# A fused transformer-like stack on one core: weights folded on the chip, fewer narrow matmuls, reordered attention copies

## The chip, the cores and the metric

One core of one Trainium2 chip runs the whole program. The metric is device time in microseconds of one execution. Matmuls run on TensorE (PE in the profile, PEld its weight loads); VectorE is DVE, ScalarE is ACT, GpSimd is POOL, and SyncE (SP) issues most DMAs. TensorE's clock is granted at one of two levels, 1.2 or 2.4 GHz; the profile gives the granted share (0.5 or 1.0).

## What is computed

`x` is 32 sequences x 32 tokens x 512. Four residual layers follow each other, and each is a "cond" and an "ffn":

```python
x = x + L0_ffn(L0_cond(x))   # long convolution with a kernel built from (log_dt, C, A); then W_up + one LoRA expert of 4
x = x + L1_ffn(L1_cond(x))   # W[condition] mixes the 32 tokens; H = y W^T + b, z = y A, softmax gates over 8 LiMEs
x = x + L2_ffn(L2_cond(x))   # (y B[id]^T) A[id]^T for one adapter of 8; router, top 2 of 8 LoRA experts + W_base + b
x = x + L3_ffn(L3_cond(x))   # paged attention, 32 query and 8 key heads, 512 cached + 32 new keys; top 16 of 64 experts

def L2_cond(x, A, B, ids):  return einsum('bnr,bor->bno', einsum('bni,bri->bnr', x, B[ids]), A[ids])
def L2_ffn(y):              # logits = y W_router^T, w = top-2 softmax, base = y W_base^T + b
    return base + 2 * einsum('ter,eor,te->to', einsum('td,erd->ter', y, lora_A), lora_B, w)
def L1_ffn(y):              # anchors are the odd tokens; every pair of tokens shares the anchor's gates
    H = y W^T + b; z = y A  # gates from H[:, anchors, :8] and z[:, anchors] . LiMEs
    return H + ((z * p_mix) Bmat) / 2
```

## The kernel before

The 1024 tokens are 8 tiles of 128. The program is a row of phases with a barrier between them, each written out by hand: every engine has its own instruction list, and semaphores order them. `Link` chains instructions of one engine by a semaphore. Most phases handle two tiles (`s` = 0, 1) per iteration; `ends_peeled` and `peeled` write the first (and last) iteration out and loop over the rest.

- **Convolution** (`s4_phase`): builds the kernel, writes it to memory, reads it back as Toeplitz matrices (`toep`, 16 loads, L346 and L351), multiplies head by head (L510); DVE keeps each head (L486), and between heads makes the rotary tables, which POOL stores in one 2 MB DMA (L219).
- **Mixing** (`mix_phase`): per tile `gate_and_up` (L643: 12 products of 36 columns, each fp32 product written as three with high and low parts; L647: 12 of 512 columns), gates on DVE (L741 to L746), a transposition and a product with `lb0` (L691, L696, 32 rows), the token mixer (L657), `ranks` (L670, L673: two sets of four fp32 products, 40 and 32 columns; for the first DVE writes `y1d`, every token replaced by its anchor, L755), `hidden` (L682, 12 products). ACT copies `w1t` to a high part (L715) once `w1_in` has counted five loads.
- **Routing** (`route_phase`): gates of layer 1 for all tiles on DVE, then per tile: `ranks` and `delta` (L922, L927), `turn_x2` (L933), `adapt` (L940), adapter mask (L1146), `widen` (L947, back to 512 columns, `y2T`, then its high and low parts), router products (L957), `base` (L964, 12 products of 512 columns), `gates` on DVE per tile (L1157 to L1171), `lora` (L974), the sum (L1182) and its transposition.
- **Projection, attention, output**, twice, for half the heads each. In attention a batch has 4 units of scores (L1580, L1582), transpositions (L1592) and values (L1610), one fresh-value product (L1618); DVE does `smin` (L1703), scaling, a copy of queries in (`fetch`, L1683) and of results out (`out`, L1735); ACT does exp (L1666) and a copy (L1655). SP reads 13 page numbers from a table into registers and issues 13 page loads a batch (`load_pages`, L1464 and L1468), then one load of new values (`vn`, L1531).
- **Experts** (`expert_phase`), last.

Of the kernel before, what the change touches and what calls it, by code (L numbers as in the profile page):

```python
# [17 lines left out]
P = 128  # L18
# [38 lines left out]
               ("invf", HD // 2), ("sinsign", HD), ("iota512", CL), ("experts", E3), ("eps", 1), ("prow", 1)]  # L57
# [7 lines left out]
def constants():  # L65
# [27 lines left out]
    put("prow", p[:, None])  # L93
    put("experts", np.arange(E3)[None])
# [70 lines left out]
class Rotary:  # L165
# [27 lines left out]
    def indices(self, pool, const_in):  # L193
# [24 lines left out]
        pool.wait_ge(self.tab_ready, 8)  # L218
        pool.dma_start(k.dram["ropetab"], self.tab[:].rearrange("p j t d -> p (j t d)")).then_inc(self.tab_out, 16)  # L219
        pool.wait_ge(self.tab_out, 16)  # L220
# [45 lines left out]

def s4_phase(k):
# [40 lines left out]
    yps = ctx.enter_context(nc.psum_tensor("yps", [P, BANKS, 512], F32))  # L308
    const_in, s4_in, u_in, zero_made, zero_out = (k.sem(n) for n in ("const_in", "s4_in", "u_in", "zero_made", "zero_out"))
# [14 lines left out]
    with nc.Block() as block:  # L324
# [64 lines left out]
        def _(dve):  # L389
# [86 lines left out]
            for name in ("wup", "gzw"):  # L476
                link(dve.tensor_copy(k.high[name][:], k.early[name][:]))
                link(TT(k.low[name][:], k.early[name][:], k.high[name][:].bitcast(F32), ALU.subtract))
# [17 lines left out]
        def _(pe):  # L496
            for j in range(2):
# [4 lines left out]
                last.then_inc(kern_done, 1)  # L502
            pe.wait_ge(lead_made, 1)
# [39 lines left out]
def mix_phase(k):  # L543
# [7 lines left out]
    lb0, bias0 = k.early["lb0"], k.early["bias0"]  # L551
    (wuph, gzh), (wupl, gzl) = ((x["wup"], x["gzw"]) for x in (k.high, k.low))
# [4 lines left out]
    a1w = sb("a1w", [P, KC, R1])  # L557
# [10 lines left out]
    zm = sb("zm", [P, 2, E0 * R0])  # L568
    zmT = sb("zmT", [E0 * R0, 2, P])
# [5 lines left out]
    y1d = sb("y1d", [P, 2, KC, P])  # L575
# [5 lines left out]
    w1_in, x_in = k.sem("w1_in"), k.sem("x_in")  # L581
    bd_ready, ys_ready, proj0_done, zm_ready, zmT_done, zmT_kept, base0_done = (
        k.sem(n) for n in ("bd_ready", "ys_ready", "proj0_done", "zm_ready", "zmT_done", "zmT_kept",
                           "base0_done"))
    x1_ready, y1T_done, y1T_kept, y1d_kept, x1b_ready, h_done, hx_kept, mix_steps = (
        k.sem(n) for n in ("x1_ready", "y1T_done", "y1T_kept", "y1d_kept", "x1b_ready", "h_done", "hx_kept",
# [5 lines left out]
    with nc.Block() as block:  # L592
        @block.sync
        def _(sp):
            sp.dma_start(xtok[:], dram["xtok"]).then_inc(x_in, 16)
            for dst, src in ((w1t, "w1t"), (a1h, "a1h"), (a1w, "a1w"), (b1, "b1"), (lime, "lime")):
                sp.dma_start(dst[:], dram[src]).then_inc(w1_in, 16)

        @block.gpsimd
        def _(pool):  # L600
# [11 lines left out]
            def body(it, first, last):  # L612
# [8 lines left out]
                for s in S2:  # L621
                    at = it * 2 + s + 1
                    pool.wait_ge(x1_ready, at)
                    if first:
                        pool.wait_ge(w1_in, 80)
                    else:
                        pool.wait_ge(hx_kept, at - 2)
# [4 lines left out]
        def _(pe):  # L632
            def gate_and_up(it, s, round):

                at = it * 2 + s + 1
                pe.wait_ge(ys_ready, at)
                if round >= 1:
                    pe.wait_ge(x1_ready, at - 2)
                if round >= 2:
                    pe.wait_ge(hx_kept, at - 4)  # L640
                for c in range(KC):
                    for n, (y, w) in enumerate(((ysh, gzh), (ysh, gzl), (ysl, gzh))):
                        pe.matmul(ps[:, s, 0:NGZ], y[:, s, c, :], w[:, c, :], start=(c == 0 and n == 0),  # L643
                                  stop=(c == KC - 1 and n == 2))
# [5 lines left out]
            def mixed(it, s, first):  # L650
# [4 lines left out]
                mixer = bd[:].rearrange("p t b d -> p (t b d)")[:, bass.ds((it * 2 + s) * P, P)]  # L655
# [5 lines left out]
            def ranks(it, s, first, last):  # L661

                at = it * 2 + s + 1
                if first:
                    pe.wait_ge(w1_in, 80)
                if not last:
                    pe.wait_ge(zm_ready, at + 2)
                pe.wait_ge(y1d_kept, at)
                for c in range(KC):
                    pe.matmul(ps[:, s, 192:192 + NH1], y1d[:, s, c, :], a1h[:, c, :], start=(c == 0), stop=(c == KC - 1))  # L670
# [1543 lines left out]
```

## Time and profile before

| | us |
|---|---|
| median of 3 runs | 1600.04 |
| runs | 1594.94, 1600.04, 1600.81 |
| profiled execution | 1594.71 |
| its span, first to last instruction | 1592.3 |
| mean granted clock | 0.968 |

Stages of the profiled execution, by the first and last product of each: convolution to 72, mixing 72 to 180, routing 180 to 272, projection to 433, attention to 779, output to 876, projection to 1031, attention to 1375, output to 1471, experts to 1592.
### The profile page before, as it was taken

The numbers are of one execution on the slowest core, as the hardware profiler recorded it, in microseconds if no ns is written. First come the engines' busy times: TensorE is split into PE (matmuls) and PEld (weight loads), VectorE is DVE, ScalarE is ACT, GpSimd is POOL, SyncE is SP. The second block draws the span as 40 slices with busy tenths as digits, with TensorE's granted clock in tenths as the row PEclk, the third lists the DMA queues.
The fourth block names the chain that finished last, engine by engine and source line by source line (L and its number), as shares of the span: only waits on it lengthen the run. The fifth ranks groups of instructions, "written<-read, shape, count | busy, mean of one in ns | idle before, by whom it ended". The sixth has DMA issues, their size and how long they took to land. (4 is left out here: it accounts for less than half of the span.)

```text
span 1592.3 us, 30561 instructions
## 1 busy us (share of the span) xinstructions
PE 1478.0 (93%) x8307; PEld 1222.2 (77%) x8307; DVE 996.2 (63%) x2583; ACT 651.0 (41%) x1810; POOL 748.2 (47%) x861
## 2 busy tenths in 40 slices
PE   2899699999899999999899999899999999899998
PEld 2778476888678888888787888678888888787777
DVE  7544555377567777777544378567777777545443
ACT  1011222466544555555311466545555555312211
POOL 6041232266566766766520266676676666200300
PEclk9888799999999999999999999999999999999999
DMA  5710212400077777777421500077777777411201
GB/s 166 265 40 0 105 37 69 133 33 29 23 205 199 208 209 207 209 207 206 138 54 35 150 30 31 24 213 202 207 208 203 211 209 207 139 46 33 90 27 40
DMA packets 190487, 200.87 MB, mean 126 GB/s; under 512 B 26499, under 2 KB 150563, under 8 KB 189156
## 3 DMA queue, kind: packets, MB, share of 16 engines
q1 hardware_dynamic: 163412, 118.31, 24.6%
q0 software_dynamic: 27024, 81.95, 18.4%
q8 instruction: 24, 0.39, 0.1%
q14 instruction: 27, 0.22, 0.0%
HBM read 189.59 MB, written 10.57 MB: 126 GB/s over the span
## 5 line engine op out<-in xcount | busy, mean ns | idle before, releaser
L1558 POOL DMA_INDIRECT vb<-in_vrows,vidx x256 | 247.8, 968 | 120.0 <-issue 69.2
L1703 DVE CUSTOM_DVE_ANT_0 smin<-sps,mask 128x576 f32<-128x576 f32 x256 | 193.7, 756 | 156.4 <-PE sps L1582 136.7
L1610 PE MATMUL ops<-pT,vb 128*128 128x128 f32 x2048 | 271.2, 276 | 0.0
L1655 ACT COPY pT<-tps 128x512 f32<-128x512 f32 x256 | 149.8, 585 | 291.9 <-PE tps L1592 266.2
L1445 POOL TENSOR_TENSOR qc<-qc,qs 128x256 f32<-128x256 f32 x160 | 158.6, 1010 | 226.8 <-DVE qs L1425 226.7
L1610 PEld LDWEIGHTS ops<-pT,vb 128*128 128x128 f32 x2048 | 249.6, 193 | 0.0
L1553 POOL DMA_INDIRECT kq<-in_kpages,kidx x186 | 187.9, 1010 | 87.9 <-POOL vidx L1546 50.1
L1666 ACT ACTIVATE pm<-smin,low 128x544 f32<-128x544 f32 x256 | 191.9, 750 | 33.8 <-DVE low L1703 33.1
L1580 PE MATMUL sps<-kq 128*128 128x288 f32 x512 | 174.6, 423 | 12.5 <-DMA kq<-in_kpages 7.6
L1592 PE MATMUL tps<-cst,pm 128*128 128x128 f32 x1024 | 157.2, 276 | 6.7 <-DVE pm L1723 5.6
L1311 PE MATMUL pq<-wh,x3h 128*128 128x512 f32 x384 | 158.7, 413 | 4.1 <-PEq L152 4.1
L1592 PEld LDWEIGHTS tps<-cst,pm 128*128 128x128 f32 x1024 | 123.0, 141 | 48.3 <-DVE pm L1723 28.7
L1582 PE MATMUL sps<-kq 128*128 128x256 f32 x512 | 155.1, 385 | 0.0
L1311 PE MATMUL pq<-wh,x3l 128*128 128x512 f32 x384 | 152.7, 398 | 0.0
L1311 PE MATMUL pq<-wl,x3h 128*128 128x512 f32 x384 | 152.3, 397 | 0.0
L1723 DVE TENSOR_SCALAR pm<-pm,rv 128x512 f32<-128x512 f32 x256 | 125.8, 491 | 0.0
L1580 PEld LDWEIGHTS sps<-kq 128*128 128x128 f32 x512 | 84.4, 195 | 48.8 <-issue 42.8
L1582 PEld LDWEIGHTS sps<-kq 128*128 128x128 f32 x512 | 99.5, 194 | 28.0
L1377 ACT ACTIVATE kq<-pq 128x128 f32<-128x128 f32 x320 | 84.0, 277 | 85.6 <-PE pq L1311 85.6
L1854 PE MATMUL acc<-woh,ohi 128*128 128x512 f32 x256 | 101.7, 397 | 8.0 <-DVE olo L1824 8.0
L1854 PE MATMUL acc<-woh,olo 128*128 128x512 f32 x256 | 101.4, 396 | 0.0
L1854 PE MATMUL acc<-wol,ohi 128*128 128x512 f32 x256 | 101.2, 395 | 0.0
(342 smaller groups left out, 2611.4 us busy)
## 6 DMA issues: line engine op xcount, KB each, us to landing
kq<-in_kpages SPq DMA_DIRECT2D x832, 64.0 KB
kq<-in_wqkv SPq DMA_DIRECT2D x48, 256.0 KB, 3.3
toep<-scratch_kpad SPq DMA_DIRECT2D x16, 512.0 KB, 4.6
worw<-in_wo SPq DMA_DIRECT2D x28, 256.0 KB, 2.7
rtab<-scratch_ropetab SPq DMA_DIRECT2D x2, 2048.0 KB, 10.7
scratch_vnew<-qc SPq DMA_DIRECT2D x64, 64.0 KB, 1.8
vn<-scratch_vnew SPq DMA_DIRECT2D x64, 64.0 KB
vb<-in_vrows,vidx POOLq DMA_INDIRECT x256
```

The costliest lines, as they stand in the source:

```text
L1311: last = pe.matmul(pq[:, t % 4, :], x[:, c, t * P:(t + 1) * P], w[:, slot, c, :], start=(i == 0), stop=(i == 3 * KC - 1))
L1445: half = pool.tensor_tensor(cos_part[:, :, o], cos_part[:, :, o], sin_part[:, :, 1 - o], ALU.add)
L1553: pool.indirect_dma_start(kb[s][:, j].rearrange("p h t -> p (h t)"), None, krows, bass.IndirectOffsetOnAxis(kidx[:, s, j:j + 1], 0)).then_ ...
L1558: pool.indirect_dma_start(vb[:, s, c, :], None, vrows, bass.IndirectOffsetOnAxis(vidx[:, s, c:c + 1], 0)).then_inc(v_in[s], 16)
L1580: pe.matmul(sps[:, us, 0, 0:CA].rearrange("p (j t) -> p j t", t=PS), q, kb[s][:, 0:CUT, h, :], start=True, stop=True)
L1582: pe.matmul(sps[:, us, 1, 0:CB].rearrange("p (j t) -> p j t", t=PS), q, kb[s][:, CUT:, h, :], start=True, stop=True).then_inc(qk_done, 1)
L1592: last = pe.transpose(tps[:, 0, c * P:(c + 1) * P], pm[:, us, c * P:(c + 1) * P], k.c("ident"))
L1610: last = pe.matmul(ops[:, s, h * P:(h + 1) * P], vb[:, s, c, h * HD:(h + 1) * HD], pT[:, us, c * P:(c + 1) * P], start=(h == 0 and c == 0) ...
L1655: act.copy(pT[:, us, :], tps[:, 0, :]).then_inc(pT_kept, 1)
L1666: act.activation(pm[:, m % 4, :], sm[:, us, 0:KL], ACT.Exp, bias=low[:, us:us + 1], scale=-1.0, accum_out=rs[:, us:us + 1]).then_inc(exp_d ...
L1703: dve.tensor_tensor_reduce(out=sm[:, us, :].rearrange("p (j n) -> p j n", j=2), in0=sps[:, us, :, 0:CA], in1=mask[:].rearrange("p (j n) -> ...
L1854: last = pe.matmul(acc[:, t, :], o[:, s, cols], w[:, s, :], start=(first and j == 0), stop=(last_head and j == 2))
```

## The change

Five kinds of edit.

1. Mixing: the gate product is four plain fp32 products (`gate`), issued ahead of `up`; `lb0` is split into three stacked parts on the chip, so its product is one rounded product of 96 rows; `y1d` and one of the two sets in `ranks` go, and one 40-column product with a constant 0/1 matrix `anchor` replaces them, from a copy `zc` that ACT makes. The loop is written out.
2. Routing: `A` of the adapters is multiplied with `W_base` and with the router's weights once (`fold`), so that `widen`, the copies of `y2T` and their split go; `base` is one fp32 product and the router another. The gates of two tiles share one chain of instructions.
3. Attention: the page numbers are read ahead of the wait for a free buffer; `vn` moves behind the next batch's page loads; `fetch` and `out` move from DVE to ACT.
4. Rotary tables are stored in four DMAs as they are ready.
5. `keep_going` adds products whose result nobody reads, at six places where TensorE waits.

```diff
+        for j in range(4):
+            pool.wait_ge(self.tab_ready, 2 * j + 2)
+            pool.dma_start(k.dram["ropetab"][:, j * TILES * HD:(j + 1) * TILES * HD], ...)
...
+def keep_going(k, pe, bank, n):
+    for _ in range(n):
+        pe.matmul(bank, k.c("ident"), k.c("iota512"), start=True, stop=True)
...
 (convolution, after the kernel's products)
+            keep_going(k, pe, idle[:], 4)
 (mixing)
-            for dst, src in ((w1t, "w1t"), (a1h, "a1h"), (a1w, "a1w"), (b1, "b1"), (lime, "lime")):
+            for dst, src in ((w1t, "w1t"), (a1h, "a1h"), (b1, "b1"), (lime, "lime")):
+            def gate(it, s):
                 for c in range(KC):
-                    for n, (y, w) in enumerate(((ysh, gzh), (ysh, gzl), (ysl, gzh))):
+                    last = pe.matmul(ps[:, s, 0:NGZ], k.y0T[:, c, t * P:(t + 1) * P], gzw[:, c, :], ...)
+                last.then_inc(gate_done, 1)
...
                 for c in range(KC):
-                    pe.matmul(ps[:, s, 192:192 + NH1], y1d[:, s, c, :], a1h[:, c, :], ...)
-                pe.wait_ge(y1T_kept, at)
-                for c in range(KC):
-                    pe.matmul(ps[:, s, 256:256 + R1], y1T[:, s, c, :], a1w[:, c, :], ...)
+                    z = pe.matmul(ps[:, s, 256:256 + NH1], y1T[:, s, c, :], a1h[:, c, :], ...)
+                z.then_inc(z_done, 1)
...
 (end of hidden)
+                pe.wait_ge(z_kept, it * 2 + s + 1)
+                pe.matmul(ps[:, s, 192:192 + NH1], k.c("anchor"), zc[:, s, :], ...).then_inc(anchor_done, 1)
...
             for s in S2:
-                gate_and_up(0, s, 0)
-            ends_peeled(pe, TILES // 2, body)
+                gate(0, s)
+            for s in S2:
+                up(0, s)
+            keep_going(k, pe, pt[:, 0, :], 2)
+            for it in range(TILES // 2):
+                body(it, it == 0, it == TILES // 2 - 1)
...
 (gates of mixing on DVE)
+                link(dve.tensor_copy(zp[:, s, 0:2 * ZR]..., bc(zm[:, s, :], 1, 2)))
+                dve.tensor_tensor(zp[:, s, 2 * ZR:], zm[:, s, :], zp[:, s, 0:ZR].bitcast(F32), ALU.subtract)...
...
 (routing)
+            keep_going(k, pe, pb[:, 1, :], 4)
+            pe.wait_ge(fold_in, 48)
+            for c in range(KC):
+                pe.matmul(pb[:, 0, :], a2T[:, c, :], w2t[:, c, :], start=(c == 0), stop=(c == KC - 1))
+            for c in range(KC):
+                fold = pe.matmul(pb[:, 1, 0:NRH], a2T[:, c, :], rw2[:, c, :], ...)
...
-            def widen(it, s):
...
+            def route(it, s):
                 pe.wait_ge(bxm_ready, it * 2 + s + 1)
+                pe.matmul(ps[:, s, 256:256 + NRH], bxm[:, s, :], low_rank[:], start=True, stop=True)...
+            def base(it, s):
+                pe.matmul(pb[:, s, :], bxm[:, s, :], low_base[:], start=True, stop=False)
...
-                base(it, 0, first)
+                for s in S2: route(it, s)
+                for s in S2: base(it, s)
...
 (end of projection)
-            for r in (R - 3, R - 2, R - 1):
-                turn(r % TILES, r)
+            turn(TILES - 3, R - 3)
+            pe.wait_ge(parts_ready, R - 3)
+            keep_going(k, pe, pq[:, 0, :], 3)
+            turn(TILES - 2, R - 2)
+            keep_going(k, pe, pq[:, 0, :], 2)
+            turn(TILES - 1, R - 1)
...
 (attention, SP)
-                    if not first:
-                        sp.wait_ge(qk_done, (b - 1) * HH)
                     if not (first and s == 0):
-                        load_pages(k, sp, hh, b, kq[s], k_in[s])
-                    if not first:
-                        sp.wait_ge(fresh_done, b - 1)
-                    sp.dma_start(vn[:, s, :], ...)
+                        pages = read_pages(k, b)
+                        if not first:
+                            sp.wait_ge(qk_done, (b - 1) * HH)
+                        load_pages(k, sp, hh, pages, kq[s], k_in[s])
+                        if not first:
+                            sp.wait_ge(fresh_done, b - 1)
+                        new_values(b - 1, 1 - s)
...
 (attention, TensorE before its first wait)
+            keep_going(k, pe, sps[:, 0, 0, :], 2)
 (attention, ACT instead of DVE)
+                    if m % HH == 1 and not (last and s == 1):
+                        fetch(i * 2 + s + 1, 1 - s)
+                    if m % HH == 3 and not (first and m < HH):
+                        out(j * 2 + 1 - s, 1 - s)
```

## Rows read from the trace of the kernel before

**Rows 1.** The page, busy time and share of the span of each engine.

```profile
PE 1478.0 (93%) x8307; PEld 1222.2 (77%) x8307; DVE 996.2 (63%) x2583; ACT 651.0 (41%) x1810; POOL 748.2 (47%) x861
```

**Rows 2.** Stretches by stage: length, busy PE PEld DVE ACT POOL, clock, DMA share, GB/s.

```profile
72.40:180.00 107.60, 99.01 (x504) 81.47 (x504) 46.86 (x124) 13.36 (x30) 26.36 (x24) 0.87 0.09 35
180.00:272.00 92.00, 77.69 (x403) 57.28 (x403) 57.03 (x197) 27.50 (x63) 33.84 (x28) 0.89 0.24 80
433.00:779.00 346.00, 334.62 (x2148) 280.70 (x2148) 254.18 (x770) 178.68 (x385) 232.24 (x288) 0.98 0.71 199
```

**Rows 3.** Timeline, convolution: start, us, engine, line, instruction [idle before, releaser].

```profile
58.44 0.65 POOL L219 DMA_DIRECT2D scratch_ropetab<-tab  x1 [22.52 <-DVE tab L259]
68.61 2.68 PE L510 MATMUL yps<-xr,toep 128*128 x16 [4.08 <-DMA toep<-scratch_kpad]
```

**Rows 4.** Timeline of PE, one iteration of mixing at full clock.

```profile
101.35 0.27 PE L643 MATMUL ps<-gzw_high,ysh 128*128 128x36 f32 x1
...
102.69 0.47 PE L647 MATMUL pb<-wup_high,ysh 128*128 128x512 f32 x1
...
105.54 0.98 PE L670 MATMUL ps<-a1h,y1d 128*128 128x40 f32 x8
106.36 1.06 PE L673 MATMUL ps<-a1w,y1T 128*128 128x32 f32 x8
107.25 0.48 PE L682 MATMUL ph<-w1h,y1h 128*128 128x512 f32 x1
...
114.94 1.98 PE L696 MATMUL pb<-lb,zmT 32*128 32x512 f32 x4
```

**Rows 5.** Timeline of ACT and PE, start of mixing.

```profile
86.37 2.18 ACT L715 CAST w1h<-w1t 128x512 fp32r<-128x512 f32 x4 [12.57 <-DMA lime<-in_lime]
...
88.76 2.27 PE L696 MATMUL pb<-lb,zmT 32*128 32x512 f32 x4 [0.68 <-ACT zmT L720]
```

**Rows 6.** A stretch of mixing at the lower clock, columns as in Rows 2.

```profile
117.60:124.50 6.90, 6.90 (x27) 6.32 (x28) 3.67 (x8) 1.07 (x2) 2.49 (x2) 0.51 0.00 0
```

**Rows 7.** Timeline of PE, routing: its start and one steady iteration.

```profile
190.42 0.59 PE L922 MATMUL pt<-cst,zs 128*32 128x128 f32 x2 [8.28 <-DVE zs L1133]
...
236.82 1.05 PE L947 MATMUL ph<-bxm,a 128*128 128x128 f32 x8
...
240.69 1.09 PE L957 MATMUL ps<-rw,y2T 128*128 128x136 f32 x8
244.40 0.38 PE L922 MATMUL pt<-cst,zs 128*32 128x128 f32 x2
...
258.72 1.09 PE L957 MATMUL ps<-rw,y2T 128*128 128x136 f32 x8
```

**Rows 8.** Timeline of DVE, routing: first and last of one tile's 14 gate instructions.

```profile
203.73 0.15 DVE L1157 COPY l<-ps 128x8 f32<-128x8 f32 x1
...
206.41 0.29 DVE L1171 TENSOR_TENSOR hw<-ps,em 128x128 f32<-128x128 f32 x1
```

**Rows 9.** Timeline of DVE and ACT, attention.

```profile
596.54 0.68 DVE L1735 COPY qkT<-ops 128x512 f32 x1
...
597.91 0.59 ACT L1655 COPY pT<-tps 128x512 f32<-128x512 f32 x1 [1.15 <-PE tps L1592]
...
599.43 0.49 DVE L1683 COPY kq<-qkT 128x640 f32 x1
...
```

**Rows 10.** Timeline of SP, attention: new values, then the next batch's page loads.

```profile
604.90 0.33 SPq L1531 DMA_DIRECT2D vn<-scratch_vnew  x1
608.24 6.54 SPq L1468 DMA_DIRECT2D kq<-in_kpages  x13
614.99 0.33 SPq L1531 DMA_DIRECT2D vn<-scratch_vnew  x1
...
709.35 0.33 SPq L1531 DMA_DIRECT2D vn<-scratch_vnew  x1
712.95 6.54 SPq L1468 DMA_DIRECT2D kq<-in_kpages  x13
```

More of the change, by code:

```diff
@@ L475, in _ @@
             dve.wait_ge(early_in, 16 * len(k.early))
[L476 to L478 removed]
+            wup, lb0, mid = k.early["wup"], k.early["lb0"], slice(E0 * R0, 2 * E0 * R0)
+            link(dve.tensor_copy(k.wup_high[:], wup[:]))
+            link(TT(k.wup_low[:], wup[:], k.wup_high[:].bitcast(F32), ALU.subtract))
+            link(dve.tensor_copy(k.lb0[:], lb0[:]))
+            link(TT(k.lb0[mid, :], lb0[mid, :], k.lb0[mid, :].bitcast(F32), ALU.subtract))
             heads = iter(range(NS))
@@ L550, in mix_phase @@
     xtok = sb("xtok", [P, TILES, D])
-    lb0, bias0 = k.early["lb0"], k.early["bias0"]
-    (wuph, gzh), (wupl, gzl) = ((x["wup"], x["gzw"]) for x in (k.high, k.low))
+    gzw, bias0 = k.early["gzw"], k.early["bias0"]
+    wuph, wupl, lb0 = k.wup_high, k.wup_low, k.lb0
+    ZR = E0 * R0
     w1t = sb("w1t", [P, KC, D])
@@ L699, in body @@
                     if not last:
-                        gate_and_up(it + 1, s, 1 if first else 2)
+                        gate(it + 1, s)
+                        up(it + 1, s)
                 ranks(it, 0, first, last)
@@ L719, in body @@
                     act.wait_ge(zmT_done, it * 2 + s + 1)
-                    act.copy(zmT[:, s, :], pt[0:E0 * R0, s, 0:P]).then_inc(zmT_kept, 1)
+                    act.copy(zmT[:, s, :], pt[0:3 * ZR, s, 0:P]).then_inc(zmT_kept, 1)
                 for s in S2:
@@ L724, in body @@
                     act.copy(y1h[:, s].rearrange("p c t -> p (c t)"), pt[:, s, :]).then_inc(y1h_kept, 1)
+                for s in S2:
+                    act.wait_ge(z_done, it * 2 + s + 1)
+                    act.copy(zc[:, s, :], ps[:, s, 256:256 + NH1]).then_inc(z_kept, 1)
             peeled(act, TILES // 2, body)
@@ L895, in _ @@
         def _(pool):
-            pool.wait_ge(w2_in, 64)
-            for c in range(KC):
-                pool.wait_ge(w2h_ready, c + 1)
-                pool.tensor_tensor(w2l[:, c, :], w2t[:, c, :], w2h[:, c, :].bitcast(F32), ALU.subtract).then_inc(w2l_ready, 1)
+            pool.wait_ge(w2_in, 32)
             for t in range(TILES):
@@ L1655, in keep, with fetch, out, body @@
                 act.copy(pT[:, us, :], tps[:, 0, :]).then_inc(pT_kept, 1)
-            def body(i, first):
+            def fetch(b, s):
+                if not isinstance(b, int) or b >= 2:
+                    act.wait_ge(qk_done, (b - 1) * HH)
+                act.copy(kq[s][:, NPP * HH:, :], k.qkT[:, bass.ds(b, 1)].rearrange("p o h n -> p (o h) n")).then_inc(kq_ready, 1)
+            def out(b, s):
+                act.wait_ge(fresh_done, b + 1)
+                act.copy(k.qkT[:, bass.ds(b, 1), HH:, :].rearrange("p o g n -> p (o g n)"), ops[:, s, :]).then_inc(o_kept, 1)
+            fetch(0, 0)
+            def body(i, first, last):
                 for m in range(NU):
                     us, u = m % 2, i * NU + m
+                    s, j = m // HH, i if m >= HH else i - 1
                     if not (first and m < 2):
@@ L1677, in _, with body @@
             dve.wait_ge(blank_done, 1)
-            def fetch(b, s):
-                if not isinstance(b, int) or b >= 2:
-                    dve.wait_ge(qk_done, (b - 1) * HH)
-                dve.tensor_copy(kq[s][:, NPP * HH:, :], k.qkT[:, bass.ds(b, 1)].rearrange("p o h n -> p (o h) n"))\
-                    .then_inc(kq_ready, 1)
-            fetch(0, 0)
-            def body(i, first, last):
+            def body(i, first):
                 for m in range(NU):
@@ L1690, in body @@
                     u, b = i * NU + m, i * 2 + s
-                    if h == 1 and not (last and s == 1):
-                        fetch(b + 1, 1 - s)
                     if h == 0:
@@ L1710, in body @@
                         keep_fresh(j * 2 + 1 - m // HH)
-                    if m % HH == 3 and not (first and m < HH):
-                        out(j * 2 + 1 - m // HH, 1 - m // HH)
             def scale(m, u, u_batch):
```

322 lines of the change are left out of this document (151 added, 171 removed).

## The prediction

> **What bounds the kernel now.** The page comes first: TensorE is busy for 93% of the span and every other engine for under two thirds [rows 1]. What is left to ask is where PE's time is work that the change removes, and where PE waits. The chain of waits reaches back only through the last stage, so I went by stages: the windows give PE's busy time for each [rows 2]. In mixing PE is busy for 99.01 of 107.60 us at a mean granted clock of 0.87, in routing for 77.69 of 92.00 at 0.89, in one half of attention for 334.62 of 346.00 at 0.98. Then I read PE's timeline in the stages that the change touches, and in attention the queue of SP, which issues the loads that PE's scores need. The profiled execution is 1594.71 us, 2.4 more than its span and 5.3 under the median of the runs, 1600.04. The sum is made against 1594.71. As both executions nearer 1600 are of the same program, a measured median may lie up to 6 above my figure; the range carries that.
>
> **Convolution.** The 2 MB store of rotary tables goes out at 58.44 and PE then waits 4.08 us for its last Toeplitz load at 68.61 [rows 3]. Four earlier stores move bytes away from that load, but into a stretch where the same loads are also under way, so most of the wait may only move. Bounds 0 and −4.1; I take **−1.5**, nearer to "moved". The products of `keep_going` there stand in a wait and cost nothing.
>
> **Mixing**, per tile at full clock. The gate's products run from 101.35 to 102.69, 1.34 us; four plain fp32 products of about the same width took 0.82 (105.54 to 106.36) [rows 4]: −0.52. The two sets in `ranks` take 1.71 (105.54 to 107.25) [rows 4]; one set of four (0.85) and the anchor product (0.2, a quarter of a set) stay: −0.65. The product with `lb0` takes 1.98 for two tiles, 0.99 each [rows 4]; `up` runs twelve rounded products of the same 512 columns in 2.85 (102.69 to 105.54), 0.24 each: −0.75. Sum −1.92, times 8 = −15.4. Two corrections. The second `lb0` product covered DVE's addition that `mixed` waits for; with 0.75 less of cover some 0.55 shows, once per pair: 4 × 0.55 = +2.2. And from 117.60 to 124.50 the clock is at 1.2 GHz although PE is busy for all of the 6.90 us [rows 6]. That comes right after the 32-row products at 114.94 [rows 4]; at half clock it holds 3.45 us of loss, and with 96 rows in their place I count half of that regained: −1.7. Mixing: **−15**, from −12 (no clock back) to −19 (all of it, and no wait).
>
> At its start the gates come first, and DVE's longer gate chain (two more small operations a tile) is early. It wins little: the `zmT` copy stands on ACT behind `w1h`, whose first copy waits 12.57 us for `lime` and starts at 86.37, and PE starts `lb0` at 88.76 [rows 5]. One load fewer ahead is 0 to −0.5; I take 0. The `keep_going` there lies in that wait. ACT's new copy `zc` is covered by `hidden`, twelve products (some 2.9 us by `up`), as the anchor product stands behind them.
>
> **Routing.** One iteration takes 258.72 − 240.69 = 18.03 us [rows 7]. For each tile the router and `base` hold PE from 240.69 to 244.40, 3.71, and `widen` (eight products, 1.05 in the row with its drain) about 0.9 [rows 7]: 9.2 us go. What comes, per tile, is one fp32 product of 512 columns (about 1.0, as `lb0` in [rows 4]) and one router product (a quarter of 1.09 [rows 7], 0.27): 2.5 per iteration. That leaves PE 11.3. Then DVE is next: one tile's 14 gate instructions took 203.73 to 206.70, 2.97 us [rows 8]; the shared chain is nearly as long but comes once (I take 3.4), with two additions of delta, two of base, two picks and two low parts behind it, each of which waits for PE or ACT at least once. That makes about 12, so an iteration of 12 to 14; I take 13. Three iterations at −5 and the last at −3: −18. The prologue is a wait of 8.28 for `zs` [rows 7]. `fold` goes into it, eight fp32 products at up to 5 us at the low clock, and the first `ranks` queue behind it and its three loads (+2 to +5), while the first `widen` and the copies of `w2t` go from the path (−3) and the clock may stay up (−2). Net −1, ±4. Routing: **−19**, from −8 to −24. POOL's and ACT's split of `w2t` goes; it is off the path.
>
> **Attention.** SP is the queue to read [rows 10]. Its 13 page loads take 6.54 us of issue; the load of new values follows, and the next batch's first page load comes 3.34 after that load began in the fastest case (604.90 to 608.24) and 3.60 in the usual one (709.35 to 712.95). From 604.90 to 614.99 a batch takes 10.09, and nearly all of it is SP's own work: issue and the reading of 13 registers. Reading the table ahead of the wait doesn't shorten the reading. It can remove only what was waiting, and the two cases differ by 3.60 − 3.34 = 0.26. The wait shows in every other batch, 16 in each half: 32 × 0.26 = −8; the first load of new values now leaves behind page loads, −0.5 a half. **−9.** The bounds are 0, and all of PE's idle time, 346.00 − 334.62 = 11.38 a half [rows 2], −22.8. I stay near the SP rows, since no row shows SP at rest. The load of new values is now behind 13 page loads, and the next batch's table read is behind the wait for `fresh_done`; the values are wanted a batch later, so this is hidden.
>
> `fetch` (0.49) and `out` (0.68) [rows 9] leave DVE for ACT. DVE is busy for 254.18 of 346 and ACT for 178.68 [rows 2]: 32 × 1.2 = 38 us change sides. That would end small waits of PE on DVE, but SP sets the pace. On ACT a copy of 512 columns took 0.59 and stood after 1.15 us without work [rows 9], so one copy fits in each such gap. I take 0; the price if they don't fit is the slow rival below. By the Trainium skill (ScalarE: Activation LUTs, section What ACT_TABLE_LOAD costs) an instruction with immediate scale and bias takes 186 ns and 0.833 ns a column, an estimate of 0.61 for 512 columns; the 0.59 row agrees, and the sum is the same by either.
>
> **Edges.** `keep_going` at the end of projection and before attention stands in waits: 0, from −0.5 to +1 a place.
>
> **Sum:** −1.5 − 15 − 19 − 9 = −44.5; 1594.7 − 44.5 = 1550. With a unit for medians above the profiled time: **1551**. Own range of this case 1538 to 1563.
>
> **The rivals.**
> 1. *Thin work loses the clock in routing.* With PE busy for 11.3 of 13 us in an iteration, each piece between waits is shorter than now, and stretches fall to 1.2 GHz; at that clock 11.3 us of PE work is 22.6, over the 18.03 of before (18 to 23 if a part of it is mere latency). For it: the clock is at 0.89 in routing even now [rows 2], and it was down in mixing with PE never idle [rows 6]. Against: `keep_going` at the head and fp32 products instead of waits. If it holds for all four iterations, routing gives nothing and some 2 of mixing's gain go too: 1551 + 19 + 2 = about 1571. The Trainium skill (TensorE: Matmul & The Clock Gate, section HAM oscillation — how this bites in real kernels) tells of bursts parted by waits, each of which starts at the low clock again; by that rule, too, the time would be 1571. The trace agrees in part: its low stretch in mixing has no wait in it [rows 6].
> 2. *Attention gives nothing:* reading moved, SP just as full. For it: [rows 10]. 1551 + 9 = 1560.
> 3. *Attention gives all:* if the reading overlaps SP's waits in full, PE sets the pace: 1551 − 22.8 + 9 = 1537. Against: SP would have to be idle 0.36 a batch, and shows it only in every other one.
> 4. *Slower: ACT's order.* ACT runs its list in order. If `fetch` or `out` waits there for PE (`qk_done`, `fresh_done`), the exp behind it is late, then DVE's scaling, then PE's transposition. Up to 1.3 us a batch in 64 batches, +83; the change is lost from 45/64 = 0.7 us a batch. For it: the copy waits 0.49 to 0.68 plus a semaphore. Against: ACT is only half busy [rows 2] and sits 1.15 before a copy [rows 9]. 1597 to 1635.
> 5. *The parts don't act as they say* (the split store and dummies change nothing, mixing gives back half to its waits): 1565.
>
> **How the numbers follow.** Forecast 0.56, rival 1 0.17, rival 2 0.12, rival 3 0.06, rival 4 0.06, rival 5 0.03. The range takes the forecast's own and rivals 1, 2, 3 and 5 with the bounds of routing: **1528 to 1585**. A measurement of this kernel can tell about 0.5%, 8 us, from no change. Slower by more: rival 4 in most of its span, 0.04. Within: its lower end and rival 1 with a bad attention, 0.04. Faster: 0.92.
>
> **What would show it.** In the windows, mixing 93 us instead of 107.6 and routing 73 instead of 92. On PE's timeline, an iteration of routing of 13; a granted clock near 0.5 there would be rival 1. On SP, always 3.3 from new values' place to page loads and batches of 10.1 to 10.3; batches of 10.4 are rival 2. On ACT, rows for `fetch` and `out` of 0.5 to 0.7; PE idle behind ACT in attention would be rival 4. In convolution, the wait for `toep` under 4.08. I am wrong if DVE's chain makes routing's iteration 15 or more, or if the attention halves differ from 341 by more than 5.

## The result, and the profile after

The changed kernel takes 1557.94 us (median of 4 runs, 1554.41 to 1559.91) against 1600.42 for the kernel before in the same comparison; ratio 0.9732, interval 0.9694 to 0.9770. The forecast was 1551, the range 1528 to 1585. The profiled execution took 1554.41 us, 40.3 less than the profiled one of before (1594.71). Where these went, counted from the last product of one stage to the last product of the next:

| stage | before, us | after, us | measured | forecast |
|---|---|---|---|---|
| convolution | 71.3 | 68.8 | −2.5 | −1.5 |
| mixing | 106.4 | 88.2 | −18.2 | −15 |
| routing | 93.3 | 75.6 | −17.7 | −19 |
| projection, both | 319.7 | 319.1 | −0.6 | 0 |
| attention, both halves | 691.0 | 691.1 | +0.1 | −9 |
| output, both, and experts | 306.8 | 305.6 | −1.2 | 0 |

So the sum of the forecast, −44.5, was near the measured −40 in part by luck: attention gave nothing where 9 were forecast, and mixing gave 3 more. The stretches of the changed kernel that answer to [rows 2], with the same columns (length, busy PE PEld DVE ACT POOL, clock, DMA share, GB/s), mixing, routing and the first attention:

```profile
69.50:159.00 89.50, 77.98 (x420) 65.53 (x420) 40.08 (x132) 14.82 (x38) 27.46 (x24) 0.94 0.11 41
159.00:234.00 75.00, 59.84 (x235) 34.65 (x235) 46.64 (x149) 15.43 (x41) 25.03 (x24) 0.86 0.28 98
396.00:742.00 346.00, 329.65 (x2152) 281.00 (x2150) 227.11 (x704) 214.03 (x450) 230.65 (x287) 1.00 0.71 199
```

In mixing PE has 21 us less to do and a better clock (0.94 for 0.87). In routing it has 18 us less at a slightly worse clock. In attention the copies have changed sides (DVE 254 to 227, ACT 179 to 214), PE's busy time fell by 5, and the length did not move.

**Mixing.** PE's timeline, the rows that answer to [rows 4] and [rows 5], and one more mixer product to measure a pair of tiles by:

```profile
84.74 1.22 PE L715 MATMUL pb<-lb_parts,zmT 96*128 96x512 f32 x2 [5.03 <-ACT zmT L744]
...
95.86 0.98 PE L656 MATMUL ps<-gzw,y0T 128*128 128x36 f32 x8
...
99.55 0.98 PE L690 MATMUL ps<-a1h,y1T 128*128 128x40 f32 x8
100.36 0.48 PE L700 MATMUL ph<-w1h,y1h 128*128 128x512 f32 x1
...
103.20 0.31 PE L703 MATMUL ps<-zc,cst 128*128 128x40 f32 x2
103.34 1.06 PE L690 MATMUL ps<-a1h,y1T 128*128 128x40 f32 x8
...
107.38 0.71 PE L715 MATMUL pb<-lb_parts,zmT 96*128 96x512 f32 x2
108.87 1.16 PE L677 MATMUL pt<-bd,x 128*128 128x128 f32 x8 [0.78 <-DVE x L811]
...
127.43 1.16 PE L677 MATMUL pt<-bd,x 128*128 128x128 f32 x8 [0.74 <-DVE x L811]
```

The same mixer product of before, in its second and third pair:

```profile
117.53 2.00 PE L657 MATMUL pt<-bd,x 128*128 x8 [0.61 <-DVE x L786]
...
142.56 1.15 PE L657 MATMUL pt<-bd,x 128*128 x8 [0.34 <-DVE x L786]
```

A pair takes 18.56 us (108.87 to 127.43). Before it took 25.03, of which nearly all of the 6.90 us of [rows 6] were at half clock, 3.45 lost: 21.6 at full clock. The work saved is thus 3.0 a pair, against 2 × 1.92 − 0.55 = 3.3 forecast. After the first stretch the clock stays up: the stretches of the changed kernel from its low one to the stage's end, and of the kernel before from its first low one to the end:

```profile
84.50:94.70 10.20, 9.44 (x29) 7.72 (x30) 4.04 (x12) 1.42 (x5) 5.94 (x5) 0.50 0.00 1
94.70:157.00 62.30, 59.00 (x346) 50.60 (x344) 28.24 (x94) 10.11 (x28) 16.26 (x14) 1.00 0.00 1
```

```profile
100.60:177.70 77.10, 75.46 (x419) 62.58 (x417) 35.30 (x97) 8.66 (x20) 15.24 (x14) 0.93 0.00 1
```

At 0.93 those 77.10 us hold two low stretches, 10.3 us together (117.6 to 124.5, as in [rows 6], and 144.9 to 148.3), so 5.2 us that the changed kernel does not lose. Four pairs at 3.0 and these 5.2 make 17.2 of the 18.2.

**Routing.** One iteration each, as [rows 7] had them by the router's first product (now L977):

```profile
179.32:195.99 16.67, 13.18 (x53) 8.30 (x54) 10.31 (x30) 2.36 (x8) 6.05 (x7) 0.80 0.15 52
195.99:207.46 11.47, 10.37 (x54) 6.42 (x53) 7.37 (x26) 3.09 (x10) 4.87 (x6) 1.00 0.20 58
207.46:221.18 13.72, 11.93 (x54) 7.57 (x53) 7.93 (x26) 3.20 (x10) 6.15 (x7) 0.88 0.23 81
```

Two things make the difference: of the 5.2 us between 11.47 at full clock and 16.67 at 0.80, PE's busy time at the lower clock has 2.8, and waits have the rest. Ahead of two of the low parts PE stands in waits of over 3 us, which steady iterations of before do not have:

```profile
187.79 1.97 PE L964 MATMUL pt<-cst,x 128*128 128x128 f32 x8 [3.07 <-DVE x L1153]
...
226.89 0.44 PE L986 MATMUL ps<-cst,hw 128*128 128x128 f32 x2 [3.37 <-DVE hw L1178]
```

**Convolution.** [rows 3] had one wait of 4.08 us for the last Toeplitz load. Now there are four shorter ones, 3.0 in all:

```profile
56.07 2.05 PE L525 MATMUL yps<-xr,toep 128*128 x16 [0.26 <-DMA toep<-scratch_kpad]
58.85 2.05 PE L525 MATMUL yps<-xr,toep 128*128 x16 [0.74 <-DMA toep<-scratch_kpad]
62.00 2.05 PE L525 MATMUL yps<-xr,toep 128*128 x16 [1.11 <-DMA toep<-scratch_kpad]
64.94 3.83 PE L525 MATMUL yps<-xr,toep 128*128 x32 [0.89 <-DMA toep<-scratch_kpad]
```

**Attention.** SP's queue, which answers to [rows 10]: page loads (L1481) and new values (L1537).

```profile
620.59 6.53 SPq L1481 DMA_DIRECT2D kq<-in_kpages  x13
627.32 0.33 SPq L1537 DMA_DIRECT2D vn<-scratch_vnew  x1
630.74 6.54 SPq L1481 DMA_DIRECT2D kq<-in_kpages  x13
638.44 0.33 SPq L1537 DMA_DIRECT2D vn<-scratch_vnew  x1
642.12 6.54 SPq L1481 DMA_DIRECT2D kq<-in_kpages  x13
648.86 0.33 SPq L1537 DMA_DIRECT2D vn<-scratch_vnew  x1
```

SP's quicker batch is there, though a little less than 0.26 is won: a batch of SP takes 10.15 (620.59 to 630.74), where the shorter of its two turns took 10.36 before; the longer one went only from 10.44 to 10.41. And it is given back in the next line: the loads end at 637.28, the load of new values goes out only at 638.44, 1.16 us later, where most batches have 0.2 us; that batch takes 11.38. What stands in between on SP is the wait for `fresh_done`. In the two halves these waits hold 4.8 and 3.6 us beyond 0.2 a batch, in the kernel before 2.7 and 1.7. Also the first product of each half comes 1.5 us later behind the end of projection than before (3.8 for 2.3, and 3.4 for 1.9), behind two products of `keep_going`; in the run without `keep_going` below it is 2.2 and 1.9 again. So this place costs more than the +1 that the forecast allowed for. The waits of the changed kernel from 450 to 700 us name PE's side (waiting engine, line, released by, us in total, times, longest):

```profile
PE sps L1600 <- DMA kq<-in_kpages: 4.5, 5, 1.5
```

### The profile page after: what moved, and what is told of

It reads as the page before. It is cut to its first block and busy times, and to the rows that moved or that the text cites. A ratio compares the mean times of both kernels' runs of the same rounds, so it can differ in the third digit from the quotient of the medians.

```text
span 1552.2 us, 30158 instructions
## 1 busy us (share of the span) xinstructions
PE 1438.6 (93%) x8091; PEld 1186.1 (76%) x8091; DVE 924.0 (60%) x2415; ACT 710.6 (46%) x1924; POOL 739.5 (48%) x860
## 3 DMA queue, kind: packets, MB, share of 16 engines
HBM read 189.72 MB, written 10.57 MB: 129 GB/s over the span
## 5 line engine op out<-in xcount | busy, mean ns | idle before, releaser
L1573 POOL DMA_INDIRECT kq<-in_kpages,kidx x186 | 180.4, 970 | 87.9 <-POOL vidx L1566 50.1
L1600 PE MATMUL sps<-kq 128*128 128x288 f32 x512 | 171.4, 416 | 23.6 <-DMA kq<-in_kpages 20.3
L1612 PEld LDWEIGHTS tps<-cst,pm 128*128 128x128 f32 x1024 | 127.2, 141 | 31.5 <-DVE pm L1753 6.6
L1753 DVE TENSOR_SCALAR pm<-pm,rv 128x512 f32<-128x512 f32 x256 | 133.3, 521 | 0.0
L1600 PEld LDWEIGHTS sps<-kq 128*128 128x128 f32 x512 | 82.6, 191 | 62.1 <-issue 56.0
L1602 PEld LDWEIGHTS sps<-kq 128*128 128x128 f32 x512 | 97.3, 190 | 26.8
## 6 DMA issues: line engine op xcount, KB each, us to landing
rtab<-scratch_ropetab SPq DMA_DIRECT2D x2, 2048.0 KB, 10.3
```

The source lines that it names most:

```text
L1573: pool.indirect_dma_start(kb[s][:, j].rearrange("p h t -> p (h t)"), None, krows, bass.IndirectOffsetOnAxis(kidx[:, s, j:j + 1], 0)).then_ ...
L1600: pe.matmul(sps[:, us, 0, 0:CA].rearrange("p (j t) -> p j t", t=PS), q, kb[s][:, 0:CUT, h, :], start=True, stop=True)
L1602: pe.matmul(sps[:, us, 1, 0:CB].rearrange("p (j t) -> p j t", t=PS), q, kb[s][:, CUT:, h, :], start=True, stop=True).then_inc(qk_done, 1)
L1612: last = pe.transpose(tps[:, 0, c * P:(c + 1) * P], pm[:, us, c * P:(c + 1) * P], k.c("ident"))
```

## The experiments

Ratios are to the kernel before, timed beside each run. "Attention" is from the first to the last product of a half: 344.2 and 342.6 us before, 342.4 and 341.6 in the changed kernel. Lengths of stages come from one profiled execution of each kernel, and where two kernels share the code of a stage they still differ: unchanged mixing takes 84.4 to 88.2 us in six executions, unchanged routing 74.9 to 78.3 in eight, and both halves of unchanged attention together 679.9 to 683.9 in four. The changed kernel's own 88.2 is the longest of the six, and differences within these spans are not counted as shown below.

**The attention edits undone.** SP's order and the copies of before, the rest as changed:

```diff
-                        pages = read_pages(k, b)
-                        if not first: sp.wait_ge(qk_done, (b - 1) * HH)
-                        load_pages(k, sp, hh, pages, kq[s], k_in[s])
+                        load_pages(k, sp, hh, b, kq[s], k_in[s])
...
-                act.copy(kq[s][:, NPP * HH:, :], ...)
+                dve.tensor_copy(kq[s][:, NPP * HH:, :], ...)
```

> The changed kernel with the attention of before put back (SP order, copies on DVE); its two added products ahead of attention stay. The changed kernel's attention runs 342.4 and 341.6 us from first to last product, before 344.2 and 342.6. Theory (the three attention edits together are worth what the traces show, about 3 us in both halves, because SP's saved 0.26 in every other batch is given back where SP now waits for fresh_done): time 3 us above the changed kernel, 1556 to 1564. Rival (the edits are worth the 9 us that the prediction gave them, and the traces hide it): 1563 to 1570.

1555.46 us, ratio 0.9739 (0.9703 to 0.9775); the changed kernel has 0.9732. Attention 340.3 and 342.7. The whole attention part of the change is worth nothing that can be measured; the 9 us of the forecast are refuted, and even the 3 us of the theory do not show.

**Without SP's wait for `fresh_done`.**

```diff
                         load_pages(k, sp, hh, pages, kq[s], k_in[s])
-                        if not first:
-                            sp.wait_ge(fresh_done, b - 1)
                         new_values(b - 1, 1 - s)
```

> The changed kernel without SP's wait for fresh_done ahead of the load of new values; the load goes into the buffer of two batches earlier, whose last reader is ahead of what SP has already waited for. Theory (that wait closes a loop of two batches: PE late by d, SP late by d): the 4.8 and 3.6 us that SP stood there beyond 0.2 a batch in the two halves come back, SP's cycle is 10.16 and 10.42 in turns, each half is 3 to 5 us shorter, about 1548. Rival (page loads land late because of the DMA engines, and SP's wait only follows): the same waits turn up at qk_done or at PE's scores, within 2 us of the changed kernel.

1544.74 us, ratio 0.9685 (0.9650 to 0.9720). Attention 336.0 and 337.7, so 6.4 and 3.8 shorter. SP's queue:

```profile
574.96 6.53 SPq L1481 DMA_DIRECT2D kq<-in_kpages  x13
581.68 0.33 SPq L1537 DMA_DIRECT2D vn<-scratch_vnew  x1
585.11 6.54 SPq L1481 DMA_DIRECT2D kq<-in_kpages  x13
591.85 0.33 SPq L1537 DMA_DIRECT2D vn<-scratch_vnew  x1
595.51 6.60 SPq L1481 DMA_DIRECT2D kq<-in_kpages  x13
```

New values follow the page loads at once each time, a batch takes 10.15 or 10.40, and what the changed kernel won per batch now arrives. With the wait gone nothing else of SP's list was changed, so 10.28, the mean of the two turns, is the most that SP's own batch can be. The wait was stricter than its buffer needs: the load goes to the buffer whose last reader was a batch earlier than the one waited for, and SP's wait for `qk_done` already lies behind that reader on PE. So the wait closed a loop over two batches; that each late landing was passed on round it fits the rows, but was not followed landing by landing.

**New values issued by ACT.** SP issues page loads only; ACT issues the load for two batches later behind its copy `out`, so SP's wait for `fresh_done` goes too.

```diff
-                        new_values(b - 1, 1 - s)
...
                 act.copy(k.qkT[...], ops[:, s, :]).then_inc(o_kept, 1)
+                if more:
+                    act.dma_start(vn[:, s, :], vnew[bass.ds((b + 2) * HH * NS, HH * NS), :]).then_inc(vn_in[s], 16)
```

> The changed kernel with the loads of new values issued by ACT right after it copies the results out, so that SP issues page loads alone. Theory (SP's issue rate sets attention): SP's batch falls by the load's 0.6 to 0.7 us, from 10.28 to about 9.65, under PE's fastest batch of 10.06; PE becomes the bound, attention is about 10.1 a batch, 5 to 8 us a half shorter than in the changed kernel, 1540 to 1545. Rival (landing of the loads sets it): as the run without the wait, 1548 or more. Second rival (the issue on ACT delays its exp): longer than the changed kernel, with PE waiting for pm.

1528.81 us, ratio 0.9577 (0.9545 to 0.9610). Attention 327.1 and 329.0, 15.3 and 12.5 shorter. The same scores on PE, one batch apart (here a line of the timeline each):

```profile
500.70 0.65 PE L1597 MATMUL sps<-kq 128*128 128x288 f32 x2
...
510.66 0.65 PE L1597 MATMUL sps<-kq 128*128 128x288 f32 x2
...
520.63 0.65 PE L1597 MATMUL sps<-kq 128*128 128x288 f32 x2
```

A batch takes 9.96 us over long rows of batches. PE is the bound now: from 450 to 700 us it is busy for 249.2 of 250. Against the run without the wait, 1544.74, the moved load is worth 16 us. The theory's direction holds, but 5 to 8 a half was about half of what came.

**The same, with the copies on DVE.** New values on ACT as above, `fetch` and `out` on DVE as before.

```diff
-                act.copy(kq[s][:, NPP * HH:, :], ...)
+                dve.tensor_copy(kq[s][:, NPP * HH:, :], ...)
-                act.copy(k.qkT[...], ops[:, s, :])
+                dve.tensor_copy(k.qkT[...], ops[:, s, :])
```

> The kernel with new values loaded by ACT, but the copies of queries in and results out on DVE as before. With the loads on ACT and copies on ACT a batch took 9.96 us, 17 in a row, and the halves 327.1 and 329.0 us. Theory (the move to ACT took PE's small waits on DVE away, which SP's pace hid until now): the waits for pm of up to 0.34 and the one for queries come back, a batch of 10.3 to 10.5, 8 to 15 us a half, 1545 to 1558. Rival (DVE had room, the move is worth nothing even with the cover gone): batches of 9.96 to 10.06, within 4 us of 1529.

1554.44 us, ratio 0.9741 (0.9710 to 0.9773). Attention 343.8 and 339.2. Batches take 10.36 and 10.57 in turns in the first half and 10.36 and 10.44 in the second, though SP is free. The copy `out` on DVE marks them:

```profile
600.30 0.69 DVE L1764 COPY qkT<-ops 128x512 f32 x1
610.66 0.69 DVE L1764 COPY qkT<-ops 128x512 f32 x1
621.23 0.68 DVE L1764 COPY qkT<-ops 128x512 f32 x1
```

The waits of this kernel from 450 to 700 us, the two that hold PE:

```profile
PEld tps L1609 <- DVE pm L1752: 15.8, 23, 0.9
...
PE tps L1609 <- DVE pm L1752: 6.6, 23, 0.5
```

In the same stretch the kernel with both on ACT has no such wait, the changed kernel 0.4 us in two. Together the four runs make a table (attention, us, both halves):

| | new values by SP | new values by ACT |
|---|---|---|
| copies by DVE | 340.3, 342.7 | 343.8, 339.2 |
| copies by ACT | 342.4, 341.6 (the changed kernel) | 327.1, 329.0 |

Either side lifted alone brings nothing, both together 25 us. SP's own batch is at most 10.28 on average (the run without the wait); with the copies on DVE it is about 10.4 (10.36 and 10.44, or 10.57), whoever loads the new values; PE's is 9.96. So two bounds lie within 0.2 us of each other above PE's. The batches of the kernel before, 10.36 and 10.44 in turns, are those of the copies on DVE, and SP follows them with short waits for PE's scores, of which the trace of before has 26:

```profile
SPq L1464 <- PE sps L1582: 7.6, 26, 0.4
```

DVE is not short of time as such: with SP free it is busy for 188.5 of the 250 us, and waits for PE's scores elsewhere in the batch (46.4 us in 47 waits). It is the order of its list around the copies that makes `pm` late. Which of the two copies does it was not tried.

**No `keep_going`.**

```diff
 def keep_going(k, pe, bank, n):
-    for _ in range(n):
-        pe.matmul(bank, k.c("ident"), k.c("iota512"), start=True, stop=True)
+    return
```

> The changed kernel with keep_going issuing nothing at all six places. Theory (they stand in waits and only keep the clock): granted clock falls after the longer waits, at the start of mixing, routing and both attention halves, 4 to 10 us of PE work at half clock in places where PE is the bound, so 3 to 8 us longer, 1558 to 1563. Rival (they delay real work, or the clock is set by other things): within 2 us of the changed kernel, or shorter.

1558.51 us, ratio 0.9764 (0.9724 to 0.9805): some 5 us longer than the changed kernel by the ratios, but their intervals overlap, so the total shows no clear difference. One place shows in the profile: the convolution ends at 70.65 instead of 68.77, and a stretch that the dummies kept at full clock is low again (columns as in [rows 2]),

```profile
33.20:40.00 6.80, 4.22 (x20) 4.25 (x21) 3.51 (x7) 0.00 (x0) 3.67 (x7) 0.50 0.95 297
```

where the changed kernel, from 33 to 40 us, has 1.00. Mixing (89.1 us), routing (76.5) and the first projection (162.2) are 0.9 to 1.2 longer than in the changed kernel, but 162.2 and 76.5 also occur with the dummies in place (projection up to 162.5), and 89.1 is only 0.9 above the span of unchanged mixing. Both attention stages together, 691.3 against 691.1, don't change.

**One store of the rotary tables.**

```diff
-        for j in range(4):
-            pool.wait_ge(self.tab_ready, 2 * j + 2)
-            pool.dma_start(k.dram["ropetab"][:, j * TILES * HD:...], self.tab[:, j]...)
+        pool.wait_ge(self.tab_ready, 8)
+        pool.dma_start(k.dram["ropetab"], self.tab[:]...)
```

> The changed kernel with the rotary tables stored in one DMA as before. Theory (four early stores keep the bytes from the last Toeplitz load): PE's wait for toep of about 4 us comes back, the convolution ends at 71.3 instead of 68.8, 2 to 3 us longer in all, 1556 to 1560. Rival (the convolution's end moved for another reason, such as its two fewer splits of weights on DVE and the smaller early loads): the end stays within 0.7 us of 68.8.

1555.65 us, ratio 0.9754 (0.9724 to 0.9785). The wait is back in one piece,

```profile
66.56 3.52 PE L523 MATMUL yps<-xr,toep 128*128 x16 [4.03 <-DMA toep<-scratch_kpad]
```

but the stage ends at 70.08, 1.3 later than in the changed kernel; in the other runs with four stores and `keep_going` it ends between 68.4 and 69.4. The stores are worth 1 to 1.5 us; the theory's 2 to 3 is too much, and the rival's 0.7 too little. The total is within its interval of the changed kernel's.

**The 32-row product with `lb0` put back.**

```diff
-                    pe.matmul(pb[:, s, :], zmT[:, s, :], lb0[:], ...)
+                    pe.matmul(pb[:, s, :], zmT[0:ZR, s, :].bitcast(F32), k.early["lb0"][0:ZR, :], ...)
```

> The changed kernel with the product with lb0 as before: one fp32 product of 32 rows, from the transposed zm; the two new operations on DVE stay. The changed kernel's mixing takes 88.2 us from the last product of the convolution to its own last, with one stretch of 10.3 us at 1.2 GHz; before it was 106.4 with four. Theory (the 32-row products let the clock fall): the stretches after them come back, 3 of 3 to 7 us, so mixing is 95 to 100 us: four pairs of 1.5 us for the second half of the product, and 5 us of clock. Rival (the clock in mixing is set by the waits at its start and the narrow products that went): one stretch as in the changed kernel, mixing 88.2 + 6 - 2 (cover for DVE) = 90 to 94.

1559.99 us, ratio 0.9788 (0.9755 to 0.9821). Mixing 90.0 us: 1.8 longer than in the changed kernel, 3.4 longer than the mean of the six executions of unchanged mixing (86.6). Its clock after the first low stretch:

```profile
95.30:158.40 63.10, 62.68 (x351) 51.63 (x349) 28.08 (x93) 10.07 (x28) 16.31 (x14) 1.00 0.00 1
```

1.00: the 32-row products alone do not bring the low stretches back. The theory, which is the prediction's, falls.

**Twelve narrow gate products; and the kernel before with fewer products in `ranks`.**

```diff
 (the changed kernel)
-                for c in range(KC):
-                    last = pe.matmul(ps[:, s, 0:NGZ], k.y0T[:, c, ...], gzw[:, c, :], ...)
+                for n in range(3):
+                    for c in range(KC):
+                        last = pe.matmul(ps[:, s, 0:NGZ], ysh[:, s, c, :], k.gzr[:, c, :], ...)
 (the kernel before, both sets of ranks)
-                for c in range(KC):
+                for c in (0,):
```

> The changed kernel with the gate's four fp32 products per tile replaced by twelve rounded ones of 36 columns, as many and as narrow as before (three passes over the same rounded parts, so the gates lack the low parts). The question is what holds the clock in mixing: one stretch of 10 us at 1.2 GHz in the changed kernel, after 84 us; before three of 3 to 10 us from 90 us on. Putting the 32-row products back did not bring them back. Theory (the twelve narrow products per tile let the clock fall): at least two more low stretches after 100 us, mixing 3 to 5 us of clock and 6 x 0.52 = 3 us of work longer, 93 to 96 us from the end of the convolution. Rival (the products of 32 and 40 columns in ranks, or nothing in particular): one low stretch as now, and the 3 us of work alone, 89 to 91.

> The kernel before with one product in place of four in each of the two sets of ranks (the other three chunks of H and z are left out), so six narrow products less a tile. Theory as in the run of the twelve gate products: the gate lets the clock fall, so the low stretches of mixing stay, about 20 us of them after 90 us, and mixing is shorter by the work alone, 8 x 1.2 = 10 us, 96. Rival (the two sets of ranks let it fall): the low stretches after the first are gone, mixing 91 or less.

These are single runs; the second leaves out three of the four chunks of both sums in `ranks`. Mixing took 89.0 us with twelve gate products (84.4 to 88.2 with four) and 92.0 in the kernel before with short sets (106.4 with whole ones). From the end of the first low stretches on, the first line of the one, the second of the other kernel:

```profile
92.70:157.90 65.20, 61.90 (x369) 53.45 (x367) 29.09 (x96) 10.11 (x28) 16.85 (x15) 1.00 0.00 1
```

```profile
99.60:162.20 62.60, 59.92 (x321) 47.68 (x320) 35.46 (x96) 8.66 (x20) 15.26 (x14) 1.00 0.00 1
```

The gate does not bring the low stretches back; with six of the eight narrow products of `ranks` gone, the kernel before has none of its later ones either (1.00 where it has 0.93), though it keeps its gate products, its 32-row products and its waits for DVE's `x` (0.61 and 0.34 us, as before). The stage is 14.4 us shorter, more than the 10 of the work alone. So in the kernel before the low stretches hang on the products of `ranks`, as far as one execution of each can tell. The reverse, a second set put back into the changed kernel, was not run.

**All that the runs pointed to.** The changed kernel with new values on ACT, and

```diff
 (mixing, ACT: the copies of w1h stand behind the first two of zmT)
+                    act.copy(zmT[:, s, :], ...)
+                if first:
                     act.wait_ge(w1_in, 64)
                     for c in range(KC): act.copy(w1h[:, c, :], w1t[:, c, :])...
 (routing, TensorE)
+                if last:  keep_going(k, pe, ph[:, 0, :], 3)
                 for s in S2: turn_hw(it, s)
+                if first: keep_going(k, pe, pt[:, 0, :], 2)
```

> The changed kernel with three edits more: new values loaded by ACT; in mixing ACT's first two zmT copies ahead of w1h (PE waits 5.0 us for them in the changed kernel); in routing five products that nobody reads, two where PE waits 3.1 us for x and three where it waits 3.4 us for hw. Theory: attention as in the run with the loads on ACT (1529); mixing 3 to 5 us shorter, as DVE has zm early and nothing else holds x1; routing's granted clock rises from 0.86 and its second to fourth iterations come to 11.5 each, 2 to 4 us shorter. About 1522. Rival for mixing: w1h or w1 itself is then late for ranks, and 0 to 2 us remain. Rival for routing: the clock falls in the same places, and the products only delay turn_hw: 0 to 2 us longer.

1518.24 us, ratio 0.9527 (0.9490 to 0.9564), 40 us under the changed kernel's median. PE's first `lb0` product in mixing now waits 0.24 us for `zmT` instead of 5.03:

```profile
81.99 0.73 PE L715 MATMUL pb<-lb_parts,zmT 96*128 96x512 f32 x2 [0.24 <-ACT zmT L740]
```

Mixing takes 82.5 us, 4.1 under the mean of unchanged mixing (1.9 to 5.7 under its executions), so w1 was not late for `ranks`. Routing takes 74.2, 2.2 under the mean of its unchanged executions (0.7 to 4.2): about the lower end of the 2 to 4 expected. Beside the run with new values on ACT, which differs from this one in these two stages alone, the ratios are 0.5% apart, 8 us.

## Why the prediction was right in its time, and where it was wrong

**Right.** The direction, the range, and the two terms that carry it, mixing and routing, though by luck in part. No run undid the fold of routing or the dropped set of `ranks`; their sizes are read from the rows. In mixing the gate takes 0.81 a tile (95.86 to 96.67), forecast 0.82; one set of `ranks` 0.81 (99.55 to 100.36), forecast 0.85; the anchor product 0.14 (103.20 to 103.34), forecast 0.2. The start of mixing hid the early gates, as forecast: PE stood 5.03 us behind ACT's copy, and from its first product to the first `lb0` product are 14.6 us, as before (14.7). The run with the copies in another order shows that this queue was the cover.

**Wrong: attention's −9.** The step was "It can remove only what was waiting, and the two cases differ by 3.60 − 3.34 = 0.26". That was about right for a batch of SP (10.36 to 10.15 in one turn) and wrong as a gain. SP keeps a wait for `fresh_done` behind the page loads, and I priced it at nothing because the values are wanted a batch later; what I did not follow is that SP's next table read and page loads stand behind it, so that PE's delay can return to PE two batches on. The run without the wait gives 10.2 us over both halves. My second rival (attention gives nothing, 0.12) had the result, by the wrong reason: SP was not just as full, it had become quicker and stood in a wait.

**Wrong in kind, though 0 was the value: the copies.** The step was "That would end small waits of PE on DVE, but SP sets the pace". With the copies on DVE, SP does not: even with the new values taken from SP, a batch stays at 10.36 and 10.44 or 10.57. SP's own batch was about 0.1 us shorter than that, so the queue that the forecast took for the bound was one that follows. The waits for `pm` of before, from 450 to 700 us, would have shown it, had I summed them instead of taking one as small; 9.8 us in some 24 batches are the 0.4 by which a batch exceeds PE's 9.96:

```profile
PEld tps L1592 <- DVE pm L1723: 9.8, 20, 0.9
```

The move to ACT was the half of a 25 us gain whose other half the change lacks. The slow rival, ACT's order, did not come: ACT's copies take 0.56 and 0.71 us,

```profile
572.07 0.71 ACT L1682 COPY kq<-qkT 128x640 f32 x1
...
577.54 0.56 ACT L1687 COPY qkT<-ops 128x512 f32 x1
```

and fit where ACT waited for PE. The Trainium skill (ScalarE: Activation LUTs, section What ACT_TABLE_LOAD costs) gives 186 ns and 0.833 ns a column, 0.72 and 0.61 as estimates; the first agrees, the second row is 0.05 shorter.

**Mis-sized: mixing's clock.** I took −1.7 and put it down to the 32-row products. It gave 5.2; putting those products back brings no low stretch back, and the single run with short sets points to the products of `ranks`. The rest of the `lb0` term, −0.75 × 8 + 2.2 of lost cover = −3.8, is not contradicted: putting the old product back costs 3.4 against the mean of unchanged mixing, 1.8 against the changed kernel. The lost cover was taken too high in it: PE waits 0.78 and 0.74 us for DVE's `x` in the rows above, where it waited 0.61 and 0.34 before, so 0.2 to 0.4 more a pair and not 0.55.

**Routing: the size held, not the iterations.** Forecast 13 each; measured 16.67, 11.47 and 13.72, against 20.9, 18.1 and 18.0 before. An iteration at full clock is quicker than I took for DVE's chain (11.47), and the clock of rival 1 does fall, in two of three iterations, without reaching 18. Its prologue gave 1.7 (19.2 us to the first router product, before 20.9), forecast 1. The last iteration, forecast at −3, gave 0.9 (11.4 us from its first router product to the end, before 12.2): there PE stands 3.37 us behind `hw`. The Trainium skill (TensorE: Matmul & The Clock Gate, section HAM oscillation — how this bites in real kernels) has bursts parted by waits start at the low clock; the wait of 3.07 us in the iteration at 0.80 agrees with it, the iteration at 0.88, whose waits are under 1 us, does not.

**Convolution:** −2.5 for −1.5. The wait moved as forecast from one into four. From its first product to its last the stage takes 44.3 us with one store and 43.9 without dummies, against 42.5 to 43.1 in the executions with both: by these lengths the stores are worth about 1.5 us, and the dummies, which I priced at nothing, about 1, with the clock up at 33 to 40 us.

## What to carry over

Before pricing an edit at "hidden by the engine that sets the pace", find the cycle of every engine and queue in that loop, waits in its order included and not only its busy time, and ask of the slowest whether it leads or follows: here two bounds within 0.2 us of each other made each single edit worth nothing and both together worth 25 us. When a wait is moved or kept on an in-order queue, follow what stands behind it round the whole loop, and check which batch its buffer really needs. A term for the clock needs an experiment: the nearest product in the trace, put back, did not bring the low clock back. And one execution of a stage is not its length: the same code of mixing took 84.4 to 88.2 us.

## Not expected of the hardware

- TensorE ran at 1.2 GHz in a stretch without a wait (6.90 busy of 6.90, [rows 6]; a wait of 0.61 us ends as it begins), and in the one run with six of eight 40- and 32-column products a tile gone it did not, with the same wait of 0.61 us. In the changed kernel, twelve products of 36 columns for the gate or 32-row products with 512 columns did not make it fall. Why the one and not the others stays open.
- SP's issue is a resource of its own: 13 page loads of 64 KB take 6.54 us to issue, 0.5 each, while the DMA engines are busy for 0.71 of the time. The load of new values, moved to ACT, where its issue took 0.34 us, was worth 16 us (1544.74 to 1528.81) once the copies were off DVE and SP's wait was gone.
